# A mixture-of-experts stage whose routed rows are added by the scatter in the output tensor

### What is the reference?

```python
h = _layernorm(x)
shared = sum(_swiglu_ffn(h, sWg[e], sWu[e], sWd[e]) for e in range(2))
probs = softmax(h @ Wr)
top_w, top_i = top_k(probs, 6)
top_w = top_w / top_w.sum(-1, keepdims=True)
gate = zeros((N, 64)).at[arange(N)[:, None], top_i].set(top_w)
routed = sum(_swiglu_ffn(h, Wg[e], Wu[e], Wd[e]) * gate[:, e:e + 1] for e in range(64))
out = x + (shared + routed + h)
```

### What was edited?

The scatter adds to the output tensor itself (`compute_op=ALU.add`) at the row's own index. `out` is first written with `x + h`, when expert 0 begins on SP; the shared experts' sum is built by itself in `x_sb` and added to `out` by five indirect DMAs of 125 rows in the Pool queue, ahead of the scatter of expert 58. As a scatter now reads and writes rows that another may also touch, each waits until the one before it has landed. The scratch tensor, the column of places in the lookup table (`LOOK` 7 to 6) with its scan, the term loads and the final additions are gone.

```diff
-LOOK = 7
+LOOK = 6
...
             def store_base():
-                sp.wait_ge(s_shb, NS * TT)
+                sp.wait_ge(s_base, 1)
                 for a, b in PARTS:
-                    sp.dma_start(base_tiles[a:b], x_sb[a:b]).then_inc(s_based, 16)
+                    sp.dma_start(out_tiles[a:b], x_sb[a:b]).then_inc(s_based, 16)
...
-                if e == FIRST_DONE - 1:
+                if e == 0:
                     store_base()
-                if e == FIRST_DONE + 1:
-                    sp.wait_ge(s_based, 32)
-                    sp.dma_start(total, flat(base_d)).then_inc(s_basef, 16)
-                if e == FIRST_DONE + 2:
-                    scattered(FIRST_DONE + 1)
-                    load_term(0)
-                    load_term(1)
...
-            for i in range(2, TOPK):
-                scattered(FIRST_DONE + i)
-                load_term(i)
...
-            for i, (a, b) in enumerate(((0, HALF), (HALF, FLAT))):
-                sp.wait_ge(s_sum, i + 1)
-                sp.dma_start(flat(out)[:, a:b], total[:, a:b]).then_inc(s_out, 16)
-            sp.wait_ge(s_out, 32)
+            sp.wait_ge(s_routed, 1)
...
             def scatter(i, b, s):
-                return pool.indirect_dma_start(y_d, bass.IndirectOffsetOnAxis(ap=place[:, i:i + 1], axis=0), yy[:, b, :], None,
-                                               bounds_check=Y_ROWS - 1, oob_is_err=False).then_inc(s, 16)
+                return pool.indirect_dma_start(out, bass.IndirectOffsetOnAxis(ap=idx[:, i:i + 1], axis=0), yy[:, b, :], None,
+                                               bounds_check=N - 1, oob_is_err=False, compute_op=ALU.add).then_inc(s, 16)
+
+            def scattered(e):
+                pool.wait_ge(s_scat[e % 2], 16 * (e // 2 + 1))
+
+            def add_shared():
+                pool.wait_ge(s_place, 1)
+                pool.wait_ge(s_shb, NS * TT)
+                for t in range(TT):
+                    pool.indirect_dma_start(out, bass.IndirectOffsetOnAxis(ap=own_row[0:TR, t:t + 1], axis=0), x_sb[:, t, :], None,
+                                            compute_op=ALU.add).then_inc(s_shadd, 16)
...
                 if e >= 1:
                     pool.wait_ge(s_ys, e)
-                    pool.wait_ge(s_place2, e)
+                    if e == 1:
+                        pool.wait_ge(s_based, 32)
+                    else:
+                        scattered(e - 2)
+                    if e == FIRST_DONE + 1:
+                        add_shared()
+                        pool.wait_ge(s_shadd, 16 * TT)
                     scatter((e - 1) % PLACES, (e - 1) % 2, s_scat[(e - 1) % 2])
...
                 if i >= TT:
                     dve.wait_ge(s_shb, i - TT + 1)
-                dve.tensor_tensor(x_sb[:, t, :], x_sb[:, t, :], bank[7][0:TR, :], ALU.add).then_inc(s_shb, 1)
+                    dve.tensor_tensor(x_sb[:, t, :], x_sb[:, t, :], bank[7][0:TR, :], ALU.add).then_inc(s_shb, 1)
+                else:
+                    dve.wait_ge(s_based, 32)
+                    dve.tensor_copy(x_sb[:, t, :], bank[7][0:TR, :]).then_inc(s_shb, 1)
...
-            then(dve, dve.tensor_tensor_scan(eqs[0:TR].rearrange("p t e -> p (t e)"), sel[0:TR].rearrange("p t e -> p (t e)"),
-                                             sel[0:TR].rearrange("p t e -> p (t e)"), 0.0, ALU.add, ALU.bypass))
-            dve.wait_ge(s_place, 1)
-            dve.tensor_tensor(rtab[:, :, :, 3].rearrange("p e t -> p t e"), E5, wide(sixes[0:TR, :]), ALU.add).then_inc(s_rtab, 1)
...
-                dve.wait_ge(s_idx, i_seen[0] + 1)
-                i_seen[0] += 1
-                return dve.scalar_tensor_tensor(place[:, i:i + 1], look[:, 3:4], float(N), idx[:, i:i + 1], ALU.mult, ALU.add)
```

More of the change, by code:

```diff
@@ L61 @@
 WINDOW = 8
-LOOK = 7
+LOOK = 6
 FAR = 8192
-Y_ROWS = TOPK * N
 XGS = 3
@@ L123, in layout @@
     m["shdn"] = arena[:, 30720:32768].rearrange("p (c n) -> p c n", c=DC)
-    m["terms"] = [arena[:, a:a + FLAT] for a in (4 * GU, 4 * GU + FLAT, 0, GU, 2 * GU, 3 * GU)]
-    m["total"] = arena[:, 24576 - FLAT:24576]
     low = sb("low", [128, 10804])
@@ L150, in layout @@
     m["onehot"] = low[:, 8256:8896].bitcast(BF16).rearrange("p (b t s) -> p b t s", b=2, t=TT)
-    m["rtab"] = low[0:TR, 8896:10016].bitcast(BF16).rearrange("p (e t c) -> p e t c", e=NX, t=TT)
+    m["rtab"] = low[0:TR, 8896:9856].bitcast(BF16).rearrange("p (e t c) -> p e t c", e=NX, t=TT)
     m["route"] = low[:, 5696:7232]
@@ L190, in gps_layer @@
         xr_d = nc.dram_tensor("xr_d", (N, D), F32).ap()
-        base_d = nc.dram_tensor("base_d", (N, D), F32).ap()
-        y_d = nc.dram_tensor("y_d", (Y_ROWS, D), F32).ap()
         sums_d = nc.dram_tensor("sums_d", (NW * W, PATHS * EXT), F32).ap()
@@ L201, in gps_layer @@
         wout_sb, rm2, acc, bias = m["wout"], m["rm2"], m["acc"], m["bias"]
-        gu, dn, shgu, shdn, terms, total = m["gu"], m["dn"], m["shgu"], m["shdn"], m["terms"], m["total"]
+        gu, dn, shgu, shdn = m["gu"], m["dn"], m["shgu"], m["shdn"]
         iota = sb("iota", [128, 768])
@@ L370, in gps_layer @@
         xrow = sb("xrow", [1, 2, 32], I32)
-        sixes = sb("sixes", [128, TT])
         idx_t = sb("idx_t", [128, PLACES, 2])
         idx = sb("idx", [128, PLACES], I32)
-        place = sb("place", [128, PLACES], I32)
+        own_row = sb("own_row", [128, TT], I32)
         gcol = sb("gcol", [128, PLACES, 2])
@@ L405, in gps_layer @@
         s_place2 = sem("s_place2")
-        s_added = sem("s_added")
         s_hot = sem("s_hot")
@@ L412, in gps_layer @@
         s_routed = sem("s_routed")
-        s_term = [sem(f"s_term{k}") for k in range(TOPK)]
-        s_sum = sem("s_sum")
         s_based = sem("s_based")
-        s_basef = sem("s_basef")
+        s_shadd = sem("s_shadd")
         s_xgTp = sem("s_xgTp")
@@ L431, in gps_layer @@
         s_scat = [sem(f"s_scat{b}") for b in range(2)]
-        s_out = sem("s_out")
         c_tab = sem("c_tab")
@@ L590, in _ @@
                 load_up(e, wu[e])
-            base_tiles = base_d.rearrange("(t p) d -> p t d", t=TT)
-            def flat(rows):
-                return rows.rearrange("n d -> (n d)").rearrange("(p f) -> p f", p=128)
+            out_tiles = out.rearrange("(t p) d -> p t d", t=TT)
             def store_base():
-                sp.wait_ge(s_shb, NS * TT)
+                sp.wait_ge(s_base, 1)
                 for a, b in PARTS:
-                    sp.dma_start(base_tiles[a:b], x_sb[a:b]).then_inc(s_based, 16)
[L601 to L611, removed]
+                    sp.dma_start(out_tiles[a:b], x_sb[a:b]).then_inc(s_based, 16)
             sp.wait_ge(s_xr, len(DVE_ROWS))
@@ L652, in _ @@
                 sp.wait_ge(s_y, NX)
-                for i in (TOPK - 2, TOPK - 1):
-                    sp.wait_ge(s_term[i], 16)
                 sp.wait_ge(c_tab, 1)
@@ L749, in _ @@
                 pool.memset(rtab[:, :, t, 0], float(t))
-                pool.memset(sixes[:, t:t + 1], float(-TOPK * t - 1))
+            pool.iota(own_row[:, :], pattern=[[TR, TT]], base=0, channel_multiplier=1)
             pool.memset(rtab[:, :, :, 2], 1.0)
@@ L787, in _ @@
                         hold(pool, "pool", s_ys, u + NX + 1)
-                        hold(pool, "pool", s_place2, u + NX + 1)
                         scatter(0, 0, c_scat)
@@ L994, in _ @@
                     act.wait_ge(s_gates, u)
-                    act.copy(rtab[:, :, :, 2 + u].rearrange("p e t -> p t e"), parts[u - 2][0:TR]).then_inc(s_rtab, 1)
+                    act.copy(rtab[:, :, :, 1 + u].rearrange("p e t -> p t e"), parts[u - 2][0:TR]).then_inc(s_rtab, 1)
                 shared_silu(u)
@@ L1477, in index @@
                     for h in range(2):
-                        dve.tensor_reduce(gcol[64 * h:64 * h + 64, i, o:o + 1], look[64 * o:64 * o + 64, 4:7], AX, ALU.add)
-                dve.wait_ge(s_idx, i_seen[0] + 1)
-                i_seen[0] += 1
-                return dve.scalar_tensor_tensor(place[:, i:i + 1], look[:, 3:4], float(N), idx[:, i:i + 1], ALU.mult, ALU.add)
-            i_seen = [0]
+                        ins = dve.tensor_reduce(gcol[64 * h:64 * h + 64, i, o:o + 1], look[64 * o:64 * o + 64, 3:6], AX, ALU.add)
+                return ins
             def mult(o, in_bank):
@@ L1546, in _ @@
             dve.tensor_copy(vrow[:, NX:NX + 1], cnt_row[:, 3 * NX:3 * NX + 1]).then_inc(s_flags, 1)
[L1548 to L1554, removed]
             GU_BANK, OV = (3, 4), 6
@@ L1591, in _ @@
                     shared_mult(n) if kind == "up" else shared_add(n)
-            for i in range(TOPK - 1):
-                add_term(i, 0)
-            dve.wait_ge(s_added, TOPK - 1)
             n_extra = dve.value_load(vrow[:, NX:NX + 1], min_val=0, max_val=MAX_EXTRA)
             with dve.If(0 < n_extra):
+                dve.wait_ge(s_y, NX)
                 xcnt, xends = cnt_row[:, NX:2 * NX], cnt_row[:, 2 * NX:3 * NX]
@@ L1623, in _ @@
                             for h in range(2):
```

(9 more changed lines are left out.)

### Where does the old version spend its time?

How to read it: one execution, slowest core, us unless ns; L and a number is a source line. 1 busy time by engine, 2 the same in 40 slices (tenths; PEclk the granted TensorE clock), 3 DMA queues, 4 the chain that set the end, 5 groups by cost and what they waited for, 6 DMA issues and landing times. The chain is left out here.

```text
span 957.2 us, 21473 instructions
## 1 busy us (share of the span) xinstructions
PE 820.8 (86%) x7565; PEld 534.5 (56%) x7565; DVE 664.5 (69%) x2020; ACT 241.9 (25%) x514; POOL 283.0 (30%) x271
## 2 busy tenths in 40 slices
PE   2377887877669299999999999999999999999971
PEld 1244454544335197667666577667666765566640
DVE  7997999999798877556555565565656655556437
ACT  2212111122310252323222232332233222223220
POOL 5666343434300103222212323223222232222110
PEclk9999999898789699999999999999999999999995
DMA  8855587666568934899989999999999999999986
GB/s 271 284 172 176 192 264 248 213 207 221 166 184 296 392 119 165 308 361 367 417 323 342 401 413 414 415 399 408 391 365 344 408 415 389 405 387 389 385 320 228
DMA packets 68743, 300.71 MB, mean 314 GB/s; under 512 B 13730, under 2 KB 14119, under 8 KB 42164
## 3 DMA queue, kind: packets, MB, share of 16 engines
q1 hardware_dynamic: 49064, 254.21, 69.1%
q0 software_dynamic: 17280, 38.48, 12.2%
q10 hardware_dynamic: 2252, 6.06, 1.7%
HBM read 290.26 MB, written 26.62 MB: 331 GB/s over the span
## 5 line engine op out<-in xcount | busy, mean ns | idle before, releaser
L1249 DVE TENSOR_TENSOR arena<-arena 128x288 f32 (+1 forms) x640 | 235.3, 441 | 14.9 <-issue 5.2
L1931 PE MATMUL bank<-arena,low 128*64 128x256 f32 x2048 | 235.1, 382 | 0.0
L1931 PEld LDWEIGHTS bank<-arena,low 128*64 128x64 f32 x2048 | 141.4, 137 | 66.9 <-issue 0.7
L1948 PE MATMUL bank<-arena,low 128*64 128x256 f32 x1392 | 163.1, 382 | 11.9 <-DMA arena<-in_L_ffn_Wd_dram 11.3
L1773 PE MATMUL bank<-arena,multi 128*32 128x256 f32 x1584 | 115.1, 423 | 65.4 <-DVE arena L1249 65.4
L757 POOL DMA_INDIRECT low<-xr_d,idx x64 | 91.1, 1424 | 199.0 <-DVE place L1481 144.0
L761 POOL DMA_INDIRECT y_d<-low,place x64 | 65.9, 1030 | 270.1 <-ACT low L1009 193.3
L1948 PEld LDWEIGHTS bank<-arena,low 128*64 128x64 f32 x1392 | 101.3, 138 | 63.5 <-issue 15.4
L1773 PEld LDWEIGHTS bank<-arena,multi 128*32 128x32 f32 x1584 | 58.5, 121 | 117.5 <-DVE arena L1249 45.8
L694 POOL DMA_INDIRECT arena<-xn_d,ssel x79 | 106.3, 1345 | 37.5 <-issue 22.0
L1009 ACT ACTIVATE low<-bank,gcol 64x256 f32<-64x256 f32 x174 | 81.7, 469 | 119.3 <-PE bank L1948 118.2
(11 more groups left out here) (220 smaller groups left out, 682.0 us busy)
## 6 DMA issues: line engine op xcount, KB each, us to landing
arena<-in_L_ffn_Wg_dram SPq DMA_DIRECT2D x64, 1024.0 KB, 18.5
arena<-in_L_ffn_Wu_dram SPq DMA_DIRECT2D x64, 1024.0 KB, 20.8
arena<-in_L_ffn_Wd_dram SPq DMA_DIRECT2D x64, 1024.0 KB, 19.1
arena<-in_edge_attr_dram SPq DMA_DIRECT2D x88, 256.0 KB, 4.4
arena<-y_d SPq DMA_DIRECT2D x5, 1250.0 KB, 10.8
sums_d<-arena ACTq DMA_DIRECT2D x18, 256.0 KB, 5.0
arena<-sums_d SPq DMA_DIRECT2D x4, 896.0 KB
arena<-in_L_mix_W_qkv_dram SPq DMA_DIRECT2D x2, 1024.0 KB, 18.1
```

Of the source, the lines that this page charges most:

```text
L1249: return dve.tensor_tensor(prod[:, buf, 0:n, EXT * p:EXT * p + EXT], x1[b][:, 0:n, bass.ds(i1, EXT)], x2[b][:, 0:n, bass.ds(i2, EXT)], ALU ...
L1931: ins = pe.matmul(out_bank[64 * h:64 * h + 64, w * HF:(w + 1) * HF], xgT[:, b, k, 64 * o:64 * o + 64], gu[:, slot, w, k, h * HF:(h + 1) * HF],
L1948: ins = pe.matmul(out_bank[64 * h:64 * h + 64, 0:HF], turned[:, 64 * k:64 * k + 64], dn[:, slot, k, h * HF:(h + 1) * HF], start=(k == 0), ...
```

### How fast was the old version?

| what | value |
|---|---|
| median of 3 runs | 955.14 us (954.46 to 956.52) |
| the profiled execution's own time | 959.03 us |
| its span in the trace | 957.2 us |
| TensorE busy | 820.8 us (86%) |
| VectorE (DVE) busy | 664.5 us (69%) |
| ScalarE (ACT) busy | 241.9 us (25%) |
| GpSimd (POOL) busy | 283.0 us (30%) |
| TensorE busy, 550 to 650 us | 100.00 us, granted clock 1.00 |
| TensorE busy, 900 to 957 us | 31.69 us, granted clock 0.80 |
| DMA share, 550 to 650 and 900 to 957 us | 1.01 and 0.78 |
| term loads (`arena<-y_d`), whole | 5 of 1250 KB, median 10.8 us to landing |

### What did the forecast say?

TensorE was taken to set the pace in the routed stage, with the end set otherwise. The sum was 955 - 10 (end) - 2 (start) + 3 (serial scatters and shared addition) = 946 us, 8 times in 10 between 936 and 964 us.

### Did it help?

Slower: a run takes 5.7% more time than it did.

The changed kernel takes 1009.01 us (median of 5 runs, 1008.24 to 1018.04) against 955.14 us before: a ratio of 1.0568, 95% interval 1.0535 to 1.0602, so 53.9 us slower. The profiled execution is the slowest of the five, 1018.04 us with a span of 1016.2 us, 9 us above the median; the profiled execution before was 4 us above its own. So the two traces stand 59.0 us apart, the medians 53.9.

A forecast was written before the change was run, and what follows sets the result against it.

The forecast's parts named there:

- the adding scatter land in about 8 us: Routed stage: an adding scatter was expected at about 8 us, just inside the period; a plain one lands in 6.9 us.
- the forecast's own period of 8.45 us: Routed stage: 24 scatters in 194 us, so one per 8.45 us.
- The way to the other side: Routed stage: a 9 us adding scatter makes the chain slower than the experts; 32 us, 978 us in all; slower: 0.24.
- no other cost in the steady part: Routed stage: TensorE, busy 100.00 of 100 us, sets the pace; the sum has no term for adding there.
- the kernel end with the last scatter's landing: End: the last scatter lands about 4.5 us after issue and the kernel can end there, 10 us saved.
- the five additions of the shared part: Near the end: they hold the Pool queue 12 to 15 us; with serial scatters, 3 us added in the sum.
- the end was forecast to give 7 us: End: 10 us saved behind the last scatter, against 3 us for serial scatters and shared addition.
- about 2 us off the start: Start: about 2 us go with the scan and the table column for places.

### Why was the prediction wrong?

The forecast was 946 us (936 to 964), a gain of 9 us; measured were 1009.01 us against 955.14. The main cause lies in the middle stretch, which the forecast took as unchanged. In the profile of before, one scatter was issued each 8.89 us (expert 0 to 57, 506.8 us); in the changed kernel each 9.91 us (564.9 us). That is 58.1 of the 59.0 us between the two spans. An adding scatter lands 9.0 us after its issue, the next is issued 0.8 us after that, and since each must wait for the one before, this chain of 9.8 us sets the pace. Gathers wait in the same Pool queue, and ScalarE waits for the buffers that the scatters hold; in this stretch TensorE idled 36 us for the two, before 3 us.

Neither half of it makes this alone. The four kernels, from the scatter of expert 0 to that of expert 57 in one trace of each:

| | no wait for the scatter before | with the wait |
|---|---|---|
| plain scatters to places of their own | 506.8 us (kernel before) | 516.7 us |
| adding scatters | 531.2 us | 564.9 us (changed kernel) |

The wait alone left the kernel's time at a ratio of 1.0019 (0.9997 to 1.0041): its 10 us in the table are for the most part a shift, as the stretch behind it was 6.6 us shorter. On top of adding scatters the wait costs 34 us by these traces. The same 531.2 us came out when the changed kernel's scatters were shared between two target tensors, so that each waited only for the one two before it; that kernel took 984.80 us, 24 us less than the changed one. So the wait is worth 24 to 34 us and the adding 24 us. The two together cost more than the sum of each alone, and the steps per expert say why: adding scatters without the wait need 9.32 us for an expert (531.2 over 57), the chain of adding scatters 9.8, the chain of plain ones only 7.9, and the slower limit sets the pace.

Point by point:

- The forecast let the adding scatter land in about 8 us, just inside the period. This step failed. It lands in 9.0 us (a plain one in 6.9). The forecast also compared the landing by itself with the period, where the chain is the landing and 0.8 us until the next issue: with 8 us it would have stood at 8.8, slower than the forecast's own period of 8.45 us, which is the mean of 500 to 700 us, and with nothing to spare against the 8.89 of the whole stretch. The way to the other side that the forecast named (landing of 9 us, chain slower than the experts, gathers held up) is what happened. It was priced at 0.5 us for an expert and 978 us in all; measured were 1.02 us for an expert (9.91 against 8.89), and 31 us more than that price.
- The forecast gave adding no other cost in the steady part. This term was put at nothing without a reason, and it failed too. The forecast read TensorE's 100 of 100 us and took it for the one bound. The DMA share of the same stretch was 1.01: the two were full together. With scatters that add and wait for nothing, the queue of gathers and scatters took 10.4% of the engines instead of 6.7% at about the same bytes, TensorE waited 23.3 us for down weights over the whole run instead of 11.3, and the middle stretch took 24.4 us more. With half a megabyte less to load for each expert it took only 1.3 us more for adding. The Trainium skill, page "DMA: Bandwidth & Descriptors", section "SDMA does more than copy", tells of small compute units inside the DMA engines, one of which adds two streams; that fits a scatter that costs the engines more time at equal counted bytes, though no trace here shows the unit itself.
- The forecast let the kernel end with the last scatter's landing, 4.5 us after its issue, and saved 10 us. The mechanism is right, the size is not. From the last scatter's issue to the end it was 15.0 us before (942.15 to 957.2) and 8.9 us after (1007.30 to 1016.2): 6 us. With the shared part's additions left out, the stretch from the scatter of expert 57 to the end took 49.9 us, against 71.0 before, 21 us less; up to 7 of these may be the shift that the wait alone showed.
- The forecast let the five additions of the shared part hold the Pool queue for 12 to 15 us, with issues of 1 us and a landing of 7, and with the serial scatters after them cost 3 us net. Too small: the issues took 2.0 us each, the last landed 14.7 us after it was issued, and they hold the queue for 24.7 us. TensorE stands 18.2 us for the gather behind them, and the end is 70.0 us instead of 49.9. So the end was forecast to give 7 us and gave 1; with these additions left out the kernel took 993.56 us.
- The forecast took about 2 us off the start. Two variants of the changed kernel issued their first scatter at 376.3 and 376.8 us, before it was 379.3; the profiled execution of the changed kernel itself had it at 381.3 us, so this trace does not show the gain.

That each scatter waits for the one before is no caution that could be dropped: the Trainium skill, "DMA: Bandwidth & Descriptors", "Rules for kernel authors", says that an accumulating DMA reads its target and writes it later with nothing holding the bytes between, so that the earlier one's semaphore must be waited for. No run here added into one tensor without that wait.

What stays open: the traced execution of the changed kernel was 9 us slower than the median of its kind. A second trace of the same stretch had 558.8 us, so the middle costs 52 to 58 us; how the typical execution stands in it was not measured, and so the wait's share is known only as 24 to 34 us. TensorE's lower granted clock (0.97 against 1.00 in that stretch) came together with its waits; no run shows what it would cost by itself.

### What carries over to other kernels?

Adding into one tensor turns independent transfers into a chain, and its step is issue to landing plus the time until the next issue (here 9.0 + 0.8 us); compare that with the period of the loop, and the landing must be that of the adding transfer, which was 2.1 us longer than the plain one. When TensorE and the DMA engines are both full, extra time of the DMA engines is paid, whatever TensorE's busy share says (24.4 us here, and 1.3 us once the engines had room). A gain at the end is worth nothing if the work that it replaces is paid once for each turn of the loop: at most 21 us gained at the end, 20 of them given back there, stood against 52 to 58 us in the middle.

### What did the runs show of the hardware?

- An indirect scatter of float32 rows that adds was issued in 1.59 us and landed in 9.0 us, a plain one in 1.02 and 6.9 us, with the DMA engines full. With a DMA share of 0.97 instead of 1.01 the adding one still took 9.1 us. At the end, with a DMA share of 0.24, adding ones landed in 4.4 to 4.9 us and followed each other at 5.2 to 5.6 us.
- With adding alone, the gather and scatter queue had 21376 packets instead of 17280 (4096 more, 64 for each of the 64 scatters) and the same bytes (38.50 and 38.48 MB), but took 14.5% instead of 12.2% of the engines' time over the span. The bytes read from HBM are counted as 290.26 MB in both: the counted bytes do not show what the adding costs.
- Five adding DMAs of 125 rows, issued 2.0 us each, took 24.7 us from the first issue until the queue went on, about 15 us after the last was issued.
